# Order of row transposes, weight splits and the last waits in a routed feed-forward kernel

## What was changed

In the step of each block TensorE does the row transposes directly behind those of z, where a quarter of the gate and up products stood between them. ScalarE and VectorE take, from block 3 on, two of each three pieces ahead of the gate and of the gated product, with the wait for the landed weights where they are an expert's first; the third stays behind. GpSimd no longer waits at the end for its last transfers and signals the sync engine; the sync engine waits for them itself. The whole diff:

```diff
--- before.py
+++ after.py
@@ -309,7 +309,6 @@
         z_lo_ready = sem("z_lo_ready")
         down_done = sem("down_done")
         o_ready = sem("o_ready")
-        all_added = sem("all_added")
 
         def quarter(q):
             return x_t[:, q * DC * 2 * P:(q + 1) * DC * 2 * P]
@@ -387,7 +386,12 @@
             sp.wait_ge(y_stored, 16 * (TILES + 1))
             sp.wait_ge(w_stored, 16)
             sp.wait_ge(out_begun, 2 * 16)
-            sp.wait_ge(all_added, 1)
+            groups = sp.value_load(group_count[0:1, 0:1], min_val=1, max_val=GROUPS)
+            half = sp.value_load(half_count[0:1, 0:1], min_val=0, max_val=1)
+            blocks = groups * UNROLL + half * HALF_GROUP + HEAD
+            for buf in range(OUTS):
+                sp.wait_ge(rows_landed[buf], ((blocks + (OUTS - 1 - buf)) // OUTS + SHARED_TURNS) * 16)
+            sp.sem_inc(sp_tick, 1)
 
         @block.scalar
         def _(act):
@@ -487,15 +491,15 @@
 
             carried = [act.alloc_register("act_begun"), act.alloc_register("act_beginning")]
 
-            def pieces(entry, half, b):
+            def pieces(entry, first, end, b):
                 with act.If(entry > 0):
                     to, of = act.snap((entry & (PLACES - 1)) * WROW), act.snap((entry % RAWS) * WROW)
-                    if half == 0:
+                    if first == 0:
                         act.wait_ge(raw_ready, entry + 1)
                         act.sem_inc(act_tick, 1)
                         act.wait_ge(down_done, b + (TILES - 1))
                         act.sem_inc(act_tick, 1)
-                    for k in range(half * HALF, (half + 1) * HALF):
+                    for k in range(first, end):
                         high_w(to, of, k)
 
             for t in range(TILES):
@@ -530,6 +534,9 @@
                 if carry:
                     for reg, value in zip(carried, entries):
                         act.reg_mov(reg, value)
+                if not fix or b > 2:
+                    pieces(begun, HALF, PIECES - 1, b)
+                    pieces(beginning, 0, HALF - 1, b)
                 gate(TILES + b, par)
                 if fix and b == 0:
                     fixed(AHEAD, 0, THIRD, None)
@@ -539,9 +546,10 @@
                 else:
                     if fix and b == 2:
                         fixed(AHEAD + 1, 2 * THIRD - PIECES, PIECES, None)
+                        pieces(beginning, 0, HALF, b)
                     else:
-                        pieces(begun, 1, b)
-                    pieces(beginning, 0, b)
+                        pieces(begun, PIECES - 1, PIECES, b)
+                        pieces(beginning, HALF - 1, HALF, b)
                 evacuate(b + (TILES - 1), 1 - par, (u - 1) % OUTS, turn)
                 return entries
 
@@ -805,10 +813,10 @@
                 for k in range(first, end):
                     low_w(entry, entry % PLACES * WROW, entry % RAWS * WROW, k)
 
-            def pieces(entry, half):
+            def pieces(entry, first, end):
                 with dve.If(entry > 0):
                     to, of = dve.snap((entry & (PLACES - 1)) * WROW), dve.snap((entry % RAWS) * WROW)
-                    for k in range(half * HALF, (half + 1) * HALF):
+                    for k in range(first, end):
                         low_w(entry, to, of, k)
 
 
@@ -852,6 +860,9 @@
                 if carry:
                     for reg, value in zip(carried, following):
                         dve.reg_mov(reg, value)
+                if not fix or b > 2:
+                    pieces(begun, HALF, PIECES - 1)
+                    pieces(beginning, 0, HALF - 1)
                 product(b, u, expert)
                 if fix and b == 0:
                     fixed(AHEAD, 0, THIRD)
@@ -861,9 +872,10 @@
                 else:
                     if fix and b == 2:
                         fixed(AHEAD + 1, 2 * THIRD - PIECES, PIECES)
+                        pieces(beginning, 0, HALF)
                     else:
-                        pieces(begun, 1)
-                    pieces(beginning, 0)
+                        pieces(begun, PIECES - 1, PIECES)
+                        pieces(beginning, HALF - 1, HALF)
                 return following
 
             of_step = None, None, dve.value_load(expert_at(0), min_val=0, max_val=E - 1)
@@ -1121,9 +1133,8 @@
                                                  part(w_hi, at, 0), part(w_lo, at, 0), chunks, DC)
                 gate_up(range(0, 1))
                 turn_z(b + (TILES - 1), 1 - par)
-                gate_up(range(1, 2))
                 turn_x(b + 1, (u + 1) % UNROLL, 1 - par, next_turn)
-                gate_up(range(2, DC - 1))
+                gate_up(range(1, DC - 1))
                 next_entry = pe.value_load(table[0:1, ENTRY, bass.ds(b + 1, 1)], min_val=1, max_val=E)
                 gate_up(range(DC - 1, DC)).then_inc(gu_done, 1)
                 following = at, next_entry, pe.value_load(table[0:1, OFFSET, bass.ds(b + 1, 1)], min_val=0, max_val=LAST_OFFSET)
@@ -1241,9 +1252,6 @@
             with pool.If(half > 0):
                 for u in range(HALF_GROUP):
                     add_last_rows(end + u, u, HALF_GROUP + u + 1)
-            for buf in range(OUTS):
-                landed(end + half * HALF_GROUP, buf)
-            pool.sem_inc(all_added, 1)
 
 
 def lay_out(x, W, Wr, A, B, gate_w, bias, Wg, Wu, Wd, Sg, Su, Sd, lang):
```

## The program it belongs to

```python
y = cond(x, language)                      # base product + gated low-rank part
scores = sigmoid(y @ gate_w.T) + bias
topk_w, topk_idx = top_k(scores, 4)
topk_w = topk_w / (sum(topk_w) + 1e-20)
cw = sum(one_hot(topk_idx, 16) * topk_w[..., None], axis=1)
z = silu(y @ Wg[e].T) * (y @ Wu[e].T)      # for each expert e, 256 wide
out = sum over e of (z * cw[:, e]) @ Wd[e].T
out = out + silu(y @ Sg.T) * (y @ Su.T) @ Sd.T
return x + out
```

## Where the time went without the edit

| | before |
|---|---|
| median of 3 runs | 302.67 us (301.98 to 304.01) |
| profiled execution | 302.72 us, span 300.9 us |
| TensorE busy | 278.8 us (93%) |
| VectorE busy | 159.8 us (53%) |
| ScalarE busy | 146.0 us (49%) |
| GpSimd busy | 109.1 us (36%) |
| granted TensorE clock | 0.986 of full speed |

### Profiler output for the unedited kernel

One profiled execution on the slowest core, in us unless ns is written; L12 is line 12 of the kernel. 1 busy time (PEld: TensorE's weight loads), 2 busy tenths in 40 slices (PEclk: granted clock), 3 DMA queues, 4 the chain that ended last, 5 costly groups with the idle time before them and its releaser, 6 DMA issues.

```text
span 300.9 us, 6038 instructions
## 1 busy us (share of the span) xinstructions
PE 278.8 (93%) x1422; PEld 219.5 (73%) x1423; DVE 159.8 (53%) x322; ACT 146.0 (49%) x298; POOL 109.1 (36%) x94
## 2 busy tenths in 40 slices
PE   6989999998989989899999999989999999999940
PEld 3967887776767667687888788778788788887720
DVE  0893653888787575825534633862656433332310
ACT  3716623323666575646536545854747343333420
POOL 0000000002108146544654565365564555544440
PEclk9999999999999999999999999999999999999995
DMA  7985112005796999999996696596475665646342
GB/s 234 409 342 209 70 39 104 1 2 70 170 329 189 332 280 290 301 258 239 269 314 127 111 319 115 108 288 136 82 132 84 131 105 114 110 100 109 46 61 35
DMA packets 17494, 50.88 MB, mean 169 GB/s; under 512 B 3536, under 2 KB 3536, under 8 KB 17424
## 3 DMA queue, kind: packets, MB, share of 16 engines
q0 software_dynamic: 9744, 22.61, 39.7%
q1 hardware_dynamic: 7136, 25.81, 23.6%
q10 hardware_dynamic: 576, 2.10, 1.8%
HBM read 35.75 MB, written 16.85 MB: 175 GB/s over the span
## 4 chain that ended last, share of the span: by engine, by line
PE 62%; DMA 13%; DVE 10%; issue 4%; ACT 4%; SPq 2%; DVEq 1%; POOL 1%; ACTq 0%; POOLq 0%
PE bank L920 18%; PE bank L922 18%; PE bank L921 17%; DMA raw<-weights 9%; PE bank L1008 5%; DMA wcond<-cond_w 3%; PE bank L985 2%; DVE w_lo L635 2%; PE bank L946 1%; DMA xg<-y_rows,row_i 1%; ACT w_hi L428 1%; DVE z_lo L786 1%; SPq L353 1%; SPq L350 1%; POOL out_rows L1207 1%
## 5 line engine op out<-in xcount | busy, mean ns | idle before, releaser
L1194 POOL DMA_INDIRECT out_rows<-o_sb,row_i x34 | 54.4, 1599 | 38.1 <-issue 17.8
L920 PE MATMUL bank<-w_hi,x_hi 128*128 (+1 forms) x152 | 66.6, 438 | 0.3 <-issue 0.2
L922 PE MATMUL bank<-w_hi,x_lo 128*128 (+1 forms) x152 | 60.0, 395 | 0.0
L921 PE MATMUL bank<-w_lo,x_hi 128*128 (+1 forms) x152 | 59.7, 392 | 0.0
L1177 POOL DMA_INDIRECT xg<-y_rows,row_i x39 | 40.4, 1035 | 50.4 <-DVE acond L801 37.4
L635 DVE TENSOR_TENSOR w_lo<-raw,w_hi (+1 forms) x72 | 45.5, 688 | 12.8 <-ACT w_hi L428 12.4
L428 ACT CAST w_hi<-raw (+1 forms) x72 | 39.9, 621 | 11.1 <-SPq L358 8.5
L465 ACT COPY o_sb<-bank 128x512 f32<-128x512 f32 x46 | 26.9, 585 | 35.9 <-PE bank L922 35.9
L920 PE MATMUL bank<-w_hi,z_hi 128*128 (+1 forms) x92 | 37.8, 411 | 6.3 <-DVE z_lo L786 6.3
L786 DVE TENSOR_TENSOR z_lo<-bank,z_hi 128x256 fp32r<-128x256 f32 x46 | 19.4, 422 | 39.1 <-ACT z_hi L455 37.8
L791 DVE TENSOR_TENSOR x_lo<-bank,x_hi 128x512 fp32r<-128x512 f32 x39 | 26.9, 689 | 23.4 <-ACT x_hi L459 23.3
(11 more groups left out here) (158 smaller groups left out, 380.0 us busy)
## 6 DMA issues: line engine op xcount, KB each, us to landing
raw<-weights SPq DMA_DIRECT2D x24, 768.0 KB, 7.2
y_rows<-y_sb SPq DMA_DIRECT2D x8, 256.0 KB, 2.0
out_rows<-o_sb POOLq DMA_DIRECT2D x8, 256.0 KB, 7.1
xT<-x_t ACTq DMA_DIRECT2D x3, 512.0 KB, 7.8
xg<-y_rows,row_i POOLq DMA_INDIRECT x39, 4.0
out_rows<-o_sb,row_i POOLq DMA_INDIRECT x34, 4.9
xT<-x_t SPq DMA_DIRECT2D x1, 512.0 KB, 7.4
wcond<-cond_w SPq DMA_DIRECT2D x1, 512.0 KB, 9.5
```

Of the source, the lines that this page charges most:

```text
L920: mm(acc, hi(c), wh(c), start=(c == 0), stop=False)
L921: mm(acc, hi(c), wl(c), start=False, stop=False)
L922: last = mm(acc, lo(c), wh(c), start=False, stop=(c == of - 1))
L1194: pool.indirect_dma_start(out=out, out_offset=bass.IndirectOffsetOnAxis(ap=row_i[:, b:b + 1], axis=0), in_=o_sb[:, b % OUTS], in_offset=No ...
```

## Measured

The kernel now needs 3.0% more time.

The change costs time: 312.14 us (median of 4 runs, 310.09 to 312.99) against 302.68 us before, a ratio of 1.0298 with a 95% interval from 1.0267 to 1.0330. The profiled execution took 311.88 us, its span is 310.0 us, 9.1 more than before.

The account below looks back on a forecast made before the run. The prediction took TensorE to bound the routed blocks, so only gaps matter: 2.2 + 0.1 + 0.5 - 0.5 - 0.3 = +2.0 us on 302.67, giving 304.7 us, 8 times in 10 between 301.2 and 306.6.

Parts of the forecast that it names:

- the term for the blocks that split two or three pieces: In about ten blocks, the gated product comes about 0.6 us later, nearly all the slack: +0.5 us in all.
- the wait of 0.92 for z in block 4: TensorE's wait at 122.71 before the change, predicted to go because z is then split in time.
- the case for 300.0 us: Strongest opposite case: block 3's weights land before its gate, both mid-run 0.9 gaps close, the end gives 0.8 or more.
- +2.2 us for block 3: Block 3's late gate makes TensorE wait about 3.1 us for the product; the 0.92 wait goes: net +2.2 us.
- +0.1 for the block with six pieces: The 0.93 gap behind six casts is traded: four pieces ahead of the product delay it about as much, +0.1 us.
- they save TensorE nothing: Transposing rows earlier saves TensorE nothing by itself; a gain comes only at the end of the kernel.
- the last landings awaited by the sync engine: At the kernel's end, awaiting them on the sync engine drops one handover, which no row prices: 0.3 us saved.
- the last product: At the end VectorE reached it 1.33 us after its previous work; earlier row transposes give back about 0.5 us.

## Looking back

### Why the prediction was wrong

The forecast was 304.7 us, with a range of 301.2 to 306.6 and within 1% as the likeliest outcome. The kernel took 312.14 us, 3% slower than before. The direction was right and block 3's standstill was foreseen. What failed is the size: the term for the blocks that split two or three pieces was far too small, and the clock had no term. Below, a block's gate is the start of ScalarE's silu for it, and its product is VectorE's gated product.

**Main cause.** Two of each three weight pieces now stand ahead of the gate and the gated product, so TensorE gets that product late, in block 3 and in ten of the eleven blocks that split from block 7 on. With these pieces alone put back behind, and the other two parts of the change kept, the kernel took 301.02 us, 0.7% less than before (ratio 0.9929, interval 0.9889 to 0.9969); a second kernel that does nearly the same took 302.35 us (0.9977, 0.9940 to 1.0013). The early pieces therefore cost 3.2 to 3.7% of the time, 10 to 11 us, and the rest of the change gives back 0.2 to 0.7%, at most about 2 us. In the traces, against the kernel of 301.02 us, 5.3 us of the loss lie between the gates of blocks 2 and 5 (21.39 against 16.09) and 6.5 between those of blocks 5 and 35 (152.24 against 145.74); the last two steps give 1.1 back.

**Block 3 waits for weights in flight: right, and nearly right in size.** The prediction let the gate of block 3 wait for the landing at 119, end near 120.6, and TensorE stand 3.1 us. The gate began at 120.03 and TensorE stood 3.54. It also held that the wait of 0.92 for z in block 4 would go, and it went. The weights didn't land before the gate, on which the case for 300.0 us hung.

**The clock: a term that was missing.** The prediction added +2.2 us for block 3; from gate 2 to gate 5 it was +5.06. TensorE, which had worked without a long gap before, stood for 3.5 us, the granted clock went from 1.00 to 0.50, the lower of the two levels (1.2 GHz), and block 4 took 7.28 us. With products of zeros in the standstill, and the gate of block 3 as late as in the changed kernel, the clock stayed at 1.00 and block 4 took 4.86 us: in the traces the fall of the clock costs 2.4 to 2.6 us on top of the standstill. The times of the whole kernel (311.21 us with the zeros) are too close to show it by themselves. The price varied: in the kernel with VectorE's pieces alone put back, a standstill of 3.0 us was followed by some 3.5 us of work at 0.50, and block 4 took 5.66 us. By the Trainium skill, page "TensorE: Matmul & The Clock Gate", section "What's actually happening", an idle array is put to 1.2 GHz; by that rule, this trace agrees, with 0.50 granted behind the gap.

**The blocks that split two or three pieces: mis-sized most.** The step read "get their product about 0.6 us later, nearly all their slack; I allow +0.5 in all", with +0.1 for the block with six pieces. TensorE waited for the product ten times between 124 and 284 us, 5.2 us in all (6.8 from start to start of the matmuls), 1.4 of it behind the six-piece block, and from the gate of block 5 to that of block 35 it was 5.7 us longer than before (152.24 for 146.50). In block 22 the product came 1.34 us late, not 0.6, on a slack of 0.82. The error was to price the pieces by execution alone. VectorE loads two registers (0.49 us each) between the row's low part and the product, and works out addresses ahead of each piece. Before, that went by while VectorE waited for silu. With pieces in that place it comes first, they follow, and then the product: in block 22 the first early low part started 1.41 us after the row's low part had ended. With VectorE's pieces alone back behind its product the waits for the product beyond block 3 were gone, gates 5 to 35 took 148.14 us instead of 152.24, and the kernel 307.33 us. So ScalarE's early casts alone don't make the product late; the 2.4 us that stay over the 145.74 of all pieces behind, 0.7 of them a wait for a gather, weren't tried further. With only the register loads moved behind the product three waits were left, the same gates took 148.62, and the kernel 310.53 us, as part of it was lost again further on (0.8 us in the last two blocks). So the low parts and the register work use up the slack together; which share each has can't be told from sums, as only the tenths beyond the slack count.

**Block 3 and the later blocks are separate losses.** With block 3 alone behind its gate the kernel took 308.64 us: 1.25% of the 3% is block 3's, clock included. In us that is 3.8, less than the 5.06 between gates 2 and 5, for block 4, with early pieces right behind block 3's late ones, then took 6.16 us from gate to gate in place of 5.01.

**Row transposes earlier: a gain that was missed.** The prediction said that they save TensorE nothing. Plain blocks went from about 4.80 to 4.75 us, 0.04 us or so a block, which over 38 blocks would be about 1.5 us. That the two groups of transposes now stand together is the only difference on TensorE; it was not run by itself, and what in it saves the 0.04 stays open.

**The end: a gain, as foreseen, but with both sizes off.** For the last landings awaited by the sync engine the prediction took 0.3 us. From the start of the last add to the end of the span it was 9.31 us before, 8.49 after (301.51 to 310.0) and 8.44 in the kernel with all pieces behind, with the landings as quick (a median of 4.7 us in all three): about 0.8. For the last product it took 0.5: gate to product went from 1.25 us (285.19 to 286.44) to 0.90 (295.44 to 296.34), a gain of 0.35.

Put together, the prediction's +2.2 should have been about +5.1 (gate 2 to gate 5), and its +0.1 and +0.5 about +5.7 (gate 5 to gate 35), the latter with the shorter plain blocks already in it; less 1.15 from the last gate to the end (14.56 us for 15.71), 0.1 in the last two steps and 0.45 by which block 2's gate already came earlier, that gives the 9.1 by which the spans differ.

### What to carry to other kernels

Work moved ahead of a critical result is priced with all that the engine's queue does there, register loads, branches and address calculations too, not by execution times: compare the slack with the time from the previous result to the first moved instruction. A wait for data in flight doesn't belong ahead of a result that TensorE needs soon, and where the trace shows that wait behind the result (here 1.84 us), the move will expose it; if TensorE then stands for some microseconds (3.0 and 3.5 here), look at the granted clock behind the gap and add the slower work. Parts of one change are worth timing apart: here two of three parts gain at most 0.7% together and the third loses over 3%.

### What the runs showed of the hardware that was not expected

- A standstill of 3.5 us in a nearly full TensorE was followed by about 6 us of work at a granted clock of 0.50, one of 3.0 us by about as much in the kernel with only the register loads moved, and by some 3.5 us in the one with VectorE's pieces put back. With six products of zeros in it, and 0.62 us of idle time left at its end, the clock stayed at 1.00.
- A register load from a table on VectorE took 0.306 us and the register operations behind it 0.183 us (medians); they show as idle time of the engine.
- With the transposes of z and of the next rows in one run of six, a block took about 0.04 us less on TensorE than with the three matmuls of one chunk between the two groups.
